# Attention pairs of an attention and expert-mixture kernel: from a stream written out in full to a hardware loop

### Which function is being tuned?

```python
x = x + attn(layernorm(x))
x = x + ffn(layernorm(x))

# attn: H = 16, dk = 8, L = 512, B = 16
rel_pos = jnp.arange(L)[None, :] - jnp.arange(L)[:, None] + (MAX_LEN - 1)
rel_k, rel_v = relative_k[rel_pos], relative_v[rel_pos]
scores = jnp.einsum('bhld,bhrd->bhlr', Q, K) * scale
scores = scores + jnp.einsum('bhld,lrd->bhlr', Q, rel_k)
attn = jax.nn.softmax(scores, axis=-1)
out = jnp.einsum('bhlr,bhrd->bhld', attn, V) + jnp.einsum('bhlr,lrd->bhld', attn, rel_v)
return out.transpose(0, 2, 1, 3).reshape(B, L, D) @ Wo.T + bo

# ffn: E = 8, S = 2, top 2
shared_out = (jnp.einsum('snh,shd->nd', sh, sw2) + sb2.sum(0)) / S
comb = jnp.einsum('nke,nk->ne', jax.nn.one_hot(topi, E), probs)
y = jnp.einsum('enh,ehd->end', gelu(jnp.einsum('nd,edh->enh', xf, w1) + b1), w2) + b2
return shared_out + jnp.einsum('ne,end->nd', comb, y)
```

### What does the change do?

On each of the five engines the Python loop over the middle pairs, which writes their instructions out three times with constant targets, becomes a hardware loop of three iterations of two pairs. The body of an iteration, the split by parity of buffers, the first and the last pair and all semaphores stay. Within the body the pair's number is now a register: the targets of the waits, the address in attn_t that DVE writes, that in inv_all, and the rows in DRAM of x and rel_scratch are computed from it as the kernel runs.

```diff
@@ sync
             pair_windows(0, 0, True, True)
-            for i in range(PAIRS // 2 - 1):
+            with sp.Fori(0, PAIRS // 2 - 1) as i:
                 pair_windows(2 * i + 1, 1, False, True)
                 pair_windows(2 * i + 2, 0, False, True)
             pair_windows(PAIRS - 1, 1, False, False)
@@ gpsimd
             pair_steps(0, True, True)
-            for i in range(PAIRS // 2 - 1):
+            with pool.Fori(0, PAIRS // 2 - 1) as i:
                 pair_steps(2 * i + 1, False, True)
                 pair_steps(2 * i + 2, False, True)
             pair_steps(PAIRS - 1, False, False)
@@ scalar
             pair_steps(0, 0, True, True)
-            for i in range(PAIRS // 2 - 1):
+            with act.Fori(0, PAIRS // 2 - 1) as i:
                 pair_steps(2 * i + 1, 1, False, True)
                 pair_steps(2 * i + 2, 0, False, True)
             pair_steps(PAIRS - 1, 1, False, False)
@@ vector
             pair_steps(0, 0, True, True)
-            for i in range(PAIRS // 2 - 1):
+            with dve.Fori(0, PAIRS // 2 - 1) as i:
                 pair_steps(2 * i + 1, 1, False, True)
                 pair_steps(2 * i + 2, 0, False, True)
             dve.wait_ge(ffn_loaded, 16 * FFN_LOADS)
@@ tensor
             pair_steps(0, 0, True, True)
-            for i in range(PAIRS // 2 - 1):
+            with pe.Fori(0, PAIRS // 2 - 1) as i:
                 pair_steps(2 * i + 1, 1, False, True)
                 pair_steps(2 * i + 2, 0, False, True)
             pair_steps(PAIRS - 1, 1, False, False)
```

### What does the profiler show before the change?

The page is one execution under the profiler, slowest core; times in us unless marked ns, Lnnn a source line. Parts: engine busy times, 40 slices in busy tenths (PEclk is TensorE's granted clock), DMA queues, the critical chain, the costliest instruction groups (busy, mean ns, idle before and its releaser), DMA issues.

```text
span 2218.6 us, 87983 instructions
## 1 busy us (share of the span) xinstructions
PE 2116.2 (95%) x37442; PEld 1547.3 (70%) x37442; DVE 1700.0 (77%) x3703; ACT 1522.2 (69%) x3290; POOL 1059.8 (48%) x992
## 2 busy tenths in 40 slices
PE   3999999999999999999999999999998999999998
PEld 1667767676677667767776777777776777777776
DVE  4787887888788888888787888788875676766665
ACT  3666666666666666666666666666665888888887
POOL 2444344345334433443444335334332777776776
PEclk7999999999999999999999999999999999999999
DMA  5112211321221122112212211222112122122110
GB/s 135 32 53 65 71 53 43 83 58 47 65 71 53 46 70 73 43 53 73 62 53 59 76 53 43 64 62 62 53 43 40 22 24 28 19 28 24 27 21 11
DMA packets 255678, 114.46 MB, mean 52 GB/s; under 512 B 142218, under 2 KB 251156, under 8 KB 255348
## 3 DMA queue, kind: packets, MB, share of 16 engines
q1 hardware_dynamic: 255348, 109.60, 20.5%
HBM read 83.34 MB, written 8.39 MB: 41 GB/s over the span
## 4 chain that ended last, share of the span: by engine, by line
PE 67%; DVE 15%; ACT 9%; issue 4%; POOL 3%; SPq 1%; DMA 0%; ACTq 0%; POOLq 0%; DVEq 0%
PE ps L1248 14%; PE ps L1187 9%; PE ps L1265 9%; PE ps L1194 7%; DVE neg_max L789 6%; PE ps L1205 6%; PE ps L1277 5%; ACT probs L579 4%; POOL probs_t L500 3%; DVE probs_t L795 3%; ACT probs L646 2%; PE ps L1431 2%; PE ps L1414 2%; PE ps L1416 2%; PE ps L1415 2%
## 5 line engine op out<-in xcount | busy, mean ns | idle before, releaser
L579 ACT ACTIVATE probs<-ps,neg_max 128x512 f32<-128x512 f32 x1024 | 694.3, 683 | 467.2 <-DVE neg_max L789 467.2
L789 DVE TENSOR_REDUCE neg_max<-ps 128x1 f32<-128x512 f32 (+1 forms) x768 | 619.1, 861 | 157.8 <-PE ps L1194 157.4
L439 POOL TENSOR_TENSOR stat_hi<-q_twice,mask8h 128x1024 f16<-128x1024 f16 x128 | 243.6, 1903 | 879.2 <-PE ps L1194 773.2
L1248 PE MATMUL ps<-const,probs 128*128 128x128 f32 x4096 | 513.7, 275 | 33.8 <-DVE probs_t L795 18.4
L1248 PEld LDWEIGHTS ps<-const,probs 128*128 128x128 f32 x4096 | 455.8, 142 | 84.0 <-ACT probs L579 36.5
L795 DVE COPY probs_t<-ps 128x512 f32<-128x512 f32 x512 | 339.9, 684 | 89.2 <-PE ps L1248 86.5
L500 POOL TENSOR_TENSOR probs_t<-probs,probs_t 128x1024 f16<-128x1024 f32 x160 | 340.1, 2134 | 109.0 <-ACT probs_t L652 109.0
L568 ACT ACTIVATE probs_t<-ps 128x512 f32<-128x512 f32 x512 | 283.9, 595 | 96.4 <-PE ps L1248 95.4
L1187 PE MATMUL ps<-keys,stat_hi 128*32 128x512 f16 x4096 | 314.4, 383 | 0.0
L1194 PE MATMUL ps<-rk_split,stat_rel 96*32 96x512 f16 (+1 forms) x4096 | 284.3, 353 | 0.0
L999 DVE SCALAR_TENSOR_TENSOR keys<-ps,comb,keys 128x128 f32<-128x128 f32 x640 | 179.8, 344 | 129.3 <-PE ps L1433 129.3
(11 more groups left out here) (136 smaller groups left out, 2867.4 us busy)
## 6 DMA issues: line engine op xcount, KB each, us to landing
rv_step<-in_rv_win SPq DMA_DIRECT2D x128, 512.0 KB, 3.8
keys<-keys SPq DMA_DIRECT2D x64, 96.0 KB, 2.3
x_pair<-in_x SPq DMA_DIRECT2D x8, 512.0 KB, 4.3
q_twice<-q_hi SPq DMA_DIRECT2D x32, 128.0 KB, 2.4
q_lo_pair<-q_lo SPq DMA_DIRECT2D x32, 128.0 KB, 2.4
rel_scratch<-rel_t SPq DMA_DIRECT2D x256, 16.0 KB, 3.2
x_pair<-in_x SPq DMA_DIRECT2D x16, 256.0 KB, 3.0
x_pair<-rel_scratch SPq DMA_DIRECT2D x64, 64.0 KB, 3.9
```

What stands on the lines that cost most here:

```text
L579: nc.scalar.activation(probs[:, q, :], ps[:, i, :], ACT.Exp, bias=neg_max[:, q:q + 1], accum_out=row_sum[parity][:, s * QUADS + q:s * QUAD ...
L789: nc.vector.tensor_reduce(neg_max[:, IN_ROUND * j + at:IN_ROUND * j + at + n], ps[:, at:at + n, :], op=ALU.max, axis=AX_X, negate=True).th ...
L1248: last = nc.tensor.transpose(ps[:, bank, rt * P:(rt + 1) * P], probs[:, q, rt * P:(rt + 1) * P], ident)
```

### How long did it take before?

| | |
|---|---|
| median of 3 runs | 2220.9 us |
| profiled execution's own time | 2220.67 us |
| its span in the profile | 2218.6 us |
| instructions in the profile | 87983 |
| PE busy | 2116.2 us (95%) |
| PE weight loads | 1547.3 us (70%) |
| DVE busy | 1700.0 us (77%) |
| ACT busy | 1522.2 us (69%) |
| POOL busy | 1059.8 us (48%) |
| chain that ended last | PE 67%, DVE 15%, ACT 9%, issue 4%, POOL 3% |
| queue q8, instruction | 264 packets, 4.33 MB, 0.8% of 16 engines |

### What did the forecast say?

The prediction took PE (TensorE), busy 97% of attention, to set the pace. To 2221 us it added 12 us of wait latency and 5 us of PE's register work, 17 us in all: 2238 us, range 2220 to 2275 us.

### Did it help?

Change in run time: +0.72%.

The changed kernel took 2237.18 us, the median of 4 runs (2234.93 to 2238.9), against 2220.78 us before (4 runs): 1.0072 times as long, with a 95% interval of 1.0057 to 1.0086. It is 16.4 us slower.

A forecast was written before the change was run, and what follows sets the result against it.

The forecast's parts named there:

- TensorE sets the pace: In the six middle pairs: PE busy 1164.75 of 1200 us of attention (97%), DVE 82%, ACT 66%.
- I see no cost of a loop's turn: Looped expert part, PE busy 423.28 of 428 us: no cost seen for a turn, none added to the sum.
- A wait on DVE and one on ACT reach TensorE in each round, 12 us after half is hidden: Attention's middle pairs: 0.13 us latency a round, 25 us over 192 rounds, half let hide in slack, 12 us left.
- The price: Register work ahead of a wait the engine comes to busy, from the expert part: 0.07 us on DVE, 0.06 on ACT.
- 16 and 1.1 us: A looped attention step on DVE: about 16 such waits, 1.1 us, lifting it from 10.2 to 11.3 us.
- a step for 12.5 us: Length taken for an attention step; DVE at 11.3 us of it would still be below PE.
- 5 us for TensorE's register work: PE's own register work ahead of the short value products in attention: 5 us added, as an estimate.
- The sum, 2238 us: Whole kernel: 2221 + 17 = 2238 us, with slower by over 0.2% given 0.68.
- the case that the prediction put on the other side, all register work hidden: Every engine's register operations fall in waits or behind queued work; time stays 2221 us; within 0.2% given 0.22.

### Why the number was right and the reason for it mostly wrong

The main cause of the 16.4 us is TensorE's own backward branch: it was taken twice and took 3.5 and 3.6 us, where a branch not taken took 0.08 us. With what followed, a second pause of 0.7 and 1.1 us and a clock at half level for 3.4 and 6.8 us, the two turns put TensorE 13.1 us behind. The rest of the six looped pairs adds 3.7 us, TensorE's register work between transposes. With only TensorE's stream looped the kernel took 17.6 us more than before; with the other four looped and TensorE's written out it took 2221.1 against 2220.65 us.

- **TensorE sets the pace: right.** It was busy 97% of the attention stretch, and nearly all the time was lost by what was done to its own stream.
- **"I see no cost of a loop's turn": this step failed.** The prediction saw none in the loop of the expert part, where TensorE was busy 423 of 428 us, and so put none into the sum for attention. There is indeed next to none in the expert part, where TensorE's six taken branches took 0.21 to 0.25 us, but that belongs to a short body: one iteration there is 688 matmuls, 688 weight loads and 88 register, semaphore and branch instructions, 1464 in all. An iteration of attention is about 16400. With the expert body doubled to about 2900, its taken branches took 3.4 and 3.9 us, the kernel took 8.6 us more, and 37 more blocks of 16 KB were fetched on the instruction queue, some 25 of them at the two turns as an estimate. In the kernel before, that queue fetched none during the six turns of the short body. So it is the length of the body, not attention's surroundings, that makes a turn dear. The missing term is 13.1 us.
- **A wait on DVE and one on ACT reach TensorE in each round, 12 us after half is hidden: this step failed as well.** With every engine but TensorE looped the ratio was 1.0004 (0.9995 to 1.0014), and in that trace TensorE's matmuls lost nothing within the three iterations; about 1 us at each turn came from the pauses of 2.6 to 3.1 us of VectorE and ScalarE. The price was too high for most waits: the prediction took 70 ns, but an `ALU_OP` of 40 ns stands on VectorE's queue for each wait of the maxima:

```profile
L788 DVEq ALU_OP  x570: 40/40/52, 250.9 to 1490.1; - x190
```

  All of VectorE's register work in a step, some 12.6 operations, sums to 0.57 us in the changed kernel, where the prediction had 16 and 1.1 us. It also took a step for 12.5 us, where the trace before has 12.8. Above all, before the change VectorE already stood idle 103 us in 1200 us, in 126 places, for the scores of these maxima:

```profile
DVE neg_max L789 <- PE ps L1194: 103.4, 126, 1.5
```

  Register work done in such idle time, or behind an operation under way, costs nothing here. A price seen between two operations that follow each other closely was multiplied by waits that mostly don't.
- **5 us for TensorE's register work: right in size.** The kernel with all the registers and no loop took 4.7 us more (1.0013 to 1.0032). It was placed ahead of the value products, though, and the traces put it at the transposes, between whose four tiles there are waits.
- **The sum, 2238 us, against 2237.2 us: an agreement by cancellation.** It held 12 us for VectorE and ScalarE that no run shows and lacked 13 us for the turns. The same sum would have given 12 us for the other four engines looped without TensorE, where 0.4 us was measured (1.4 us by the lag of the matmuls within the six pairs). For those four the case that the prediction put on the other side, all register work hidden, is what happened.

The Trainium skill, "Runtime: NRT & Kernel Launch", section "Instruction fetch mechanics", says that each engine's instruction memory holds 2048 instructions on PE and 512 on most other engines and is refilled in blocks of 16 KiB, and that a taken branch whose target is not in the current window of 2 pages forces a fetch before execution goes on. With the sizes of the memories the measured branches agree: 1464 instructions in TensorE's body, 0.2 us; about 2900, 3.4 us and more; on VectorE 1056 instructions lie between two turns of attention, and its next instruction came 2.9 us behind the branch. With a window of two such blocks they do not: at 256 instructions a block by the same section, TensorE's body of 1464 would fill more than five, as an estimate, and it turned without a fetch. The bodies of GpSimd and SyncE in attention, 234 and 320 instructions, started again 0.3 to 0.4 us behind their branches.

What stays open: why a second pause of 0.7 and 1.1 us follows each turn of attention, some 2.3 us behind the first. It is TensorE's own, since with its stream alone looped it was there too, at 0.45 and 0.67 us; behind the turns of the doubled expert body there was none. How the 13.1 us divide between pause and clock no run isolated, but the pauses alone sum to 8.3 us, and 10.2 us at half clock cost at most 5.1 us as an estimate, which together is 13.4 us. The length at which a turn becomes dear was not measured: on TensorE it lies between 1464 and about 2900 instructions.

### What carries over to other kernels?

In this case a hardware loop cost the pacing engine a refetch at each turn where its body was long (about 2900 instructions or more), and nothing to speak of where it was short (1464): 3.5 us against 0.2 us, and 4.2 to 7.5 us with what it drags behind. So look at the branch rows of that engine's own queue, count its instructions in an iteration, and let the engines with slack loop (0.4 us here, within the noise) while the pacing one is written out, or give it a short body. Don't carry the price of a turn from a short loop to a long one, and before multiplying a price by a count of waits, ask how many of those waits the engine comes to busy.

### What did the hardware show that was not expected?

- Branches on TensorE's queue: 76 to 83 ns not taken, 207 to 252 ns taken with a body of 1464 instructions, 3361 to 3872 ns taken with one of about 2900 or 16400. Of the two long bodies, the one over five times as long was no dearer: 3473 to 3684 ns.
- On VectorE the branch row of the attention loop itself stays at 55 to 63 ns and the pause comes behind it: 2.9 us to the next instruction at the first turn. A look at the branch row alone would miss it there.
- Stops of 3.2 and 3.3 us on TensorE were followed by a clock at half level for 3.4 us at one turn (a mean of 0.69 over 5 us) and for 6.8 us at the other (0.51 over 5 us), so two turns whose pauses differ by 0.5 us cost 5.6 and 7.5 us. With TensorE alone looped it was the same again: 3.4 and 6.8 us, 5.5 and 7.4 us.
